# Last 512-row tile of the second feed-forward phase finished in four blocks of 128 rows

### What is the reference?

```python
def _layernorm(h, gamma, beta):
    mu = jnp.mean(h, axis=-1, keepdims=True)
    var = jnp.var(h, axis=-1, keepdims=True)
    return (h - mu) * jax.lax.rsqrt(var + EPS) * gamma + beta

def ffn(x, ...):
    x_mixed = _mix(x, mix_kernel)
    h = jnp.einsum('bsd,pdm->bspm', x_mixed, W1) + b1
    stacked_paths = jnp.einsum('bspm,pmd->bspd', h, W2) + b2
    scores = jnp.tanh(x_mixed @ Wo1 + bo1) @ Wo2 + bo2
    weights = jax.nn.one_hot(jnp.argmax(scores, axis=-1), 9)
    collapsed = jnp.einsum('bspd,bsp->bsd', stacked_paths, weights)
    return _layernorm(x + collapsed, gamma, beta)

x = x + 0.5 * ffn(_layernorm(x), ...)
x = x + attention(_layernorm(x), ...)
x = x + 0.5 * ffn(_layernorm(x), ...)
```

### What does the change do?

The last tile of the second phase (tile 15) takes other routines. TensorE computes it block by block: all five chunks of 128 rows into a bank of its own (banks 6, 7, 0, 1), then the next block. Result, squares, scale, scaling and residual sum are done for each block, with semaphores of their own, and each block is stored by a DMA of its own. VectorE's order becomes: result of tile 14, results of blocks 0 to 2, scaling and residual sum of tile 14, result of block 3, then scaling and residual sum of blocks 0 to 3. TensorE now waits for all of the tile's hidden chunks before the first block. GpSimd adds `beta` for tile 15 ahead of the scale of tile 14 (in both phases), and works out four scales of one column each where it had one of four columns.

```diff
--- before.py
+++ after.py
@@ -212,6 +212,9 @@
         o_psum, y_done, sq_done, r_eps, r_rstd = (sem("o_psum"), sem("y_done"), sem("sq_done"), sem("r_eps"),
                                                   sem("r_rstd"))
         scaled_done, xb_done, x1_done, stored = sem("scaled_done"), sem("xb_done"), sem("x1_done"), sem("stored")
+        last_psum, last_y, last_sq, last_eps = sem("last_psum"), sem("last_y"), sem("last_sq"), sem("last_eps")
+        last_rstd, last_scaled, last_added = sem("last_rstd"), sem("last_scaled"), sem("last_added")
+        last_stored = [sem(f"last_stored{u}") for u in range(SUB)]
 
         a_hi, a_lo, aT_psum, aT_hi, aT_lo = sem("a_hi"), sem("a_lo"), sem("aT_psum"), sem("aT_hi"), sem("aT_lo")
         q_psum, q_hi_done, spare_free = sem("q_psum"), sem("q_hi_done"), [sem("spare_free0"), sem("spare_free1")]
@@ -306,6 +309,7 @@
         last_banks = PS[:, 4:6, :]
 
         AHEAD_ROWS = 2
+        ROW_BANKS = (6, 7, 0, 1)
 
         def over_steps(eng, step):
 
@@ -375,6 +379,10 @@
         def left_over(ph, t):
 
             return ph == 0 and t >= NTT - 2
+
+        def by_rows(ph, t):
+
+            return ph == 1 and t == NTT - 1
 
         def turns():
             return range(-STATS, NTT + 1)
@@ -477,6 +485,12 @@
                         sp.wait_ge(stored, 16 * g)
                     sp.dma_start(dram_tile(dst, t), rows4(n_rows(t))).then_inc(stored, 16)
 
+                def store_by_rows(t):
+                    for u in range(SUB):
+                        sp.wait_ge(last_added, u + 1)
+                        sp.dma_start(dram_tile(dst, t)[:, u, :],
+                                     cols(n_rows(t), u * D, D)).then_inc(last_stored[u], 16)
+
                 for t in range(NT) if ph == 0 else ():
                     load_rows(t)
                     if t == 2:
@@ -486,7 +500,9 @@
                         spread(t + ROUTE)
                     if ph == 0 and t == 1:
                         load_attention_weights()
-                    if on(t - 1):
+                    if on(t - 1) and by_rows(ph, t - 1):
+                        store_by_rows(t - 1)
+                    elif on(t - 1):
                         store(t - 1)
                         if ph == 1 and t == 1:
                             sp.wait_ge(x2_stored, 16 * NTT + 1)
@@ -554,7 +570,9 @@
             for b in range(B):
                 attention(b)
             ffn(1, x2_t, out_t)
-            sp.wait_ge(stored, 16 * 2 * NTT)
+            sp.wait_ge(stored, 16 * (2 * NTT - 1))
+            for u in range(SUB):
+                sp.wait_ge(last_stored[u], 16)
 
         @block.gpsimd
         def _(pool):
@@ -612,10 +630,24 @@
                     g.tensor_tensor(rows4(x_rows(t)), rows4(x_rows(t)),
                                     beta_b[:, :].unsqueeze(1).to_broadcast([P, SUB, D]), ALU.add).then_inc(xb_done, 1)
 
+                def row_scales():
+                    pool.wait_ge(scaled_done, 2 * NTT - 1)
+                    for u in range(SUB):
+                        pool.wait_ge(last_sq, u + 1)
+                        g.tensor_scalar(y_var[:, u:u + 1], y_sq[:, u:u + 1], 1.0 / D, EPS, ALU.mult, ALU.add)\
+                            .then_inc(last_eps, 1)
+                        pool.wait_ge(last_eps, u + 1)
+                        g.tensor_tensor(y_rstd[:, u:u + 1], y_var[:, u:u + 1], half[:, u:u + 1], ALU.pow)\
+                            .then_inc(last_rstd, 1)
+
                 def turn(t):
-                    if on(t - 1):
+                    if t == NTT - 1:
+                        residual(t)
+                    if on(t - 1) and by_rows(ph, t - 1):
+                        row_scales()
+                    elif on(t - 1):
                         result_scale(t - 1)
-                    if on(t):
+                    if on(t) and t < NTT - 1:
                         residual(t)
                     if on(t + STATS) and not early(ph, t + STATS):
                         k = use(ph, t + STATS)
@@ -862,6 +894,34 @@
                     v.scalar_tensor_tensor(out=n_rows(t), in0=out_banks(t).rearrange("p a b -> p (a b)"),
                                            scalar=1.0 / (XS * WS), in1=n_rows(t), op0=ALU.mult, op1=ALU.add)\
                         .then_inc(y_done, 1)
+
+                def row_result(t, u):
+
+                    dve.wait_ge(last_psum, u + 1)
+                    at = cols(n_rows(t), u * D, D)
+                    v.scalar_tensor_tensor(out=at, in0=PS[:, ROW_BANKS[u], 0:D],
+                                           scalar=1.0 / (XS * WS), in1=at, op0=ALU.mult, op1=ALU.add)\
+                        .then_inc(last_y, 1)
+
+                def row_added(t, u):
+
+                    at = cols(n_rows(t), u * D, D)
+                    dve.wait_ge(last_rstd, u + 1)
+                    v.scalar_tensor_tensor(out=at, in0=at, scalar=y_rstd[:, u:u + 1], in1=gamma_b[:, :],
+                                           op0=ALU.mult, op1=ALU.mult).then_inc(last_scaled, 1)
+                    dve.wait_ge(last_scaled, u + 1)
+                    v.tensor_tensor(at, at, cols(x_rows(t), u * D, D), ALU.add).then_inc(last_added, 1)
+
+                def last_turns(t):
+                    result(t - 1)
+                    for u in range(SUB - 1):
+                        row_result(t, u)
+                    result_scaled(ph, t - 1)
+                    result_added(ph, t - 1)
+                    row_result(t, SUB - 1)
+                    dve.wait_ge(xb_done, use(ph, t) + 1)
+                    for u in range(SUB):
+                        row_added(t, u)
 
                 def added_sums(t):
 
@@ -975,8 +1035,10 @@
                     if ph == 0 and t == FOLD:
                         fold_offsets()
 
-                for t in turns():
+                for t in turns() if ph == 0 else turns()[:-2]:
                     turn(t)
+                if ph == 1:
+                    last_turns(NTT - 1)
 
             def attention(b):
                 s_last = b * NT - 1
@@ -1307,6 +1369,14 @@
                     ins = a.activation(cols(square, u * D, D), cols(n_rows(t), u * D, D), ACT.Square, accum_out=y_sq[:, u:u + 1])
                 ins.then_inc(sq_done, 1)
 
+            def row_squares(t):
+
+                act.wait_ge(r_eps, use(1, t))
+                for u in range(SUB):
+                    act.wait_ge(last_y, u + 1)
+                    a.activation(cols(square, u * D, D), cols(n_rows(t), u * D, D), ACT.Square,
+                                 accum_out=y_sq[:, u:u + 1]).then_inc(last_sq, 1)
+
             def first_key_rows(t):
 
                 act.wait_ge(f_scaled, t + 1)
@@ -1394,7 +1464,9 @@
                     if ph == 0 and t == NTT - 1:
                         first_key_rows(0)
                         first_key_rows(1)
-                    if last and not (ph == 0 and t == NTT):
+                    if last and by_rows(ph, t - 1):
+                        row_squares(t - 1)
+                    elif last and not (ph == 0 and t == NTT):
                         squares(ph, t - 1)
                     if rows_on(ph, t + ROWS):
                         normalised(ph, t + ROWS)
@@ -1745,7 +1817,24 @@
                     if c == HC - 1:
                         ins.then_inc(o_psum, 1)
 
+                def path_by_rows(t):
+                    g = use(ph, t)
+                    pe.wait_ge(nT_done, g + 1)
+                    pe.wait_ge(hlo_done, groups_before(ph, t) + len(GROUPS) - 1)
+                    pe.wait_ge(hm_done, HC * g + HC)
+                    for u in range(SUB):
+                        dst = PS[:, ROW_BANKS[u], 0:D]
+                        for c in range(LAST):
+                            split_product(dst, [((cols(chunk(hhi, t, c), u * P, P), cols(chunk(hlo, t, c), u * P, P)),
+                                                 (w2_hi[:, c, :], w2_lo[:, c, :]))],
+                                          c == 0, False, skip=True)
+                        t_.matmul(dst, cols(masked_chunk(t, LAST), u * P, P), w2_last[:, :], start=False, stop=True,
+                                  skip_group_check=True).then_inc(last_psum, 1)
+
                 def turn(t):
+                    if by_rows(ph, t):
+                        path_by_rows(t)
+                        return
                     here, second, choose = on(t), on(t + HIDDEN), on(t + ROUTE)
                     if ph == 0 and t == 0:
                         pe.wait_ge(w2_ready, 1)
```

### Where does the old version spend its time?

How to read it: one execution, slowest core, us unless ns; L and a number is a source line. 1 busy time by engine, 2 the same in 40 slices (tenths; PEclk the granted TensorE clock), 3 DMA queues, 4 the chain that set the end, 5 groups by cost and what they waited for, 6 DMA issues and landing times.

```text
span 1442.5 us, 24659 instructions
## 1 busy us (share of the span) xinstructions
PE 1335.2 (93%) x7700; PEld 772.8 (54%) x7700; DVE 1181.9 (82%) x2326; ACT 922.6 (64%) x1717; POOL 328.1 (23%) x359
## 2 busy tenths in 40 slices
PE   3999998898999999999898999999998879999995
PEld 2567766664455454545354455454544346777764
DVE  5999999887787787778877778787778768989986
ACT  5666765366566766566875666767666866667641
POOL 2254543442010000130020101000310004545422
PEclk9899999999999999999999999999999989999998
DMA  5243333310010000002100010000102212333221
GB/s 159 52 126 108 98 119 93 93 44 31 30 45 16 29 15 15 28 17 74 45 15 30 30 45 15 29 30 1 44 1 90 72 32 60 114 107 99 91 81 59
DMA packets 86985, 82.18 MB, mean 57 GB/s; under 512 B 8539, under 2 KB 86884, under 8 KB 86884
## 3 DMA queue, kind: packets, MB, share of 16 engines
q1 hardware_dynamic: 86884, 80.91, 18.7%
HBM read 55.43 MB, written 25.46 MB: 56 GB/s over the span
## 4 chain that ended last, share of the span: by engine, by line
PE 62%; DVE 17%; issue 9%; ACT 7%; POOL 2%; DMA 1%; DVEq 0%; ACTq 0%; POOLq 0%; SPq 0%
PE PS L1641 56%; DVE R L1051 2%; DVE R L1045 2%; PE PS L1739 2%; PE PS L1649 2%; DVE run_max L1039 2%; ACT R L1481 2%; ACT R L1485 1%; DVE x_st L1073 1%; PE PS L1710 1%; DMA R<-in_L_attn_x 1%; DVE R L821 1%; POOL R L612 1%; DVE R L908 1%; ACT R L1440 1%
## 5 line engine op out<-in xcount | busy, mean ns | idle before, releaser
L1641 PE MATMUL PS<-R 128*128 128x512 f16 (+3 forms) x3456 | 720.4, 363 | 35.3 <-DVE R L1051 27.1
L1641 PEld LDWEIGHTS PS<-R 128*128 128x128 f16 (+1 forms) x3456 | 327.1, 98 | 395.3 <-DVE R L1051 53.4
L1051 DVE TENSOR_TENSOR R<-R 128x512 f16<-128x512 f32 (+3 forms) x288 | 188.8, 655 | 96.9 <-ACT R L1485 95.2
L1472 ACT ACTIVATE R<-PS 128x512 f32 (+5 forms) x288 | 160.3, 558 | 157.8 <-PE PS L1641 157.7
L1481 ACT ACTIVATE R<-R 128x512 f32<-128x512 f32 (+4 forms) x288 | 169.6, 589 | 56.0 <-DVE R L1045 55.2
L1641 PE MATMUL PS<-R,w_hi 128*128 128x512 f16 x640 | 196.6, 390 | 4.3 <-DVE R L805 4.3
L1641 PE MATMUL PS<-w_hi,R 128*128 128x256 f16 x1024 | 188.2, 273 | 10.9 <-DVE R L862 10.9
L1485 ACT ACTIVATE R<-R 128x512 f16<-128x512 f32 (+3 forms) x288 | 171.1, 594 | 26.7 <-ACT R L1481 0.4
L1039 DVE TENSOR_TENSOR run_max<-run_max,R 128x512 f32<-128x512 f32 (+3 forms) x272 | 180.8, 665 | 8.4 <-DVE run_max L1039 1.7
L1045 DVE TENSOR_TENSOR R<-R,max_row 128x512 f32<-128x512 f32 (+4 forms) x288 | 186.9, 649 | 0.5 <-ACT max_row L1549 0.5
L579 POOL TENSOR_SCALAR veps<-mv 128x4 f32<-128x4 f32 x48 | 16.4, 342 | 648.0 <-issue 376.9
(11 more groups left out here) (124 smaller groups left out, 1749.9 us busy)
## 6 DMA issues: line engine op xcount, KB each, us to landing
R<-x_scratch SPq DMA_DIRECT2D x48, 512.0 KB, 4.1
x_scratch<-R SPq DMA_DIRECT2D x32, 512.0 KB, 3.2
R<-oh_scratch SPq DMA_DIRECT2D x32, 320.0 KB
R<-in_L_attn_x SPq DMA_DIRECT2D x16, 512.0 KB, 5.6
R<-oh_scratch SPq DMA_DIRECT2D x32, 256.0 KB
out<-R SPq DMA_DIRECT2D x16, 512.0 KB, 3.1
R<-in_L_ffn_W SPq DMA_DIRECT2D x2, 288.0 KB
R<-in_L_ffn_W SPq DMA_DIRECT2D x1, 512.0 KB
```

What stands on the lines that cost most here:

```text
L1051: v.tensor_tensor(p_lo[:, i * TT + lo:(i + 1) * TT], pf[:, (i % 2) * TT + lo:(i % 2 + 1) * TT], p_hi[:, i * TT + lo:(i + 1) * TT], ALU.sub ...
L1472: a.activation(cols(ring, ring_m + i * TT + lo, TT - lo), ps_s[:, i, lo:], ACT.Abs, scale=1.0 / (QS * XS * D ** 0.5)).then_inc(abs_done, 1)
L1641: ins = t_.matmul(dst, w, xx, start=start and n == 0, stop=stop and n == last, skip_group_check=skip)
```

### How fast was the old version?

| | us |
|---|---|
| time, median of 3 runs | 1445.7 (1445.36 to 1446.14) |
| time of the profiled execution | 1444.34 |
| its span | 1442.5 |
| TensorE busy | 1335.2 (93% of the span) |
| VectorE busy | 1181.9 (82%) |
| ScalarE busy | 922.6 (64%) |
| GpSimd busy | 328.1 (23%) |
| TensorE after 1428 us from the span's start | 0.0 of 15 |

### Did it help?

Change in run time: -0.26%.

The changed kernel takes 1441.1 us (median of 9 runs) against 1445.1 us for the kernel before (9 runs beside it). The ratio is 0.9974, 95% interval 0.9964 to 0.9985: about 3.8 us less, between 2.2 and 5.2.

A forecast was written before the change was run, and what follows sets the result against it. The prediction took the serial chain on small engines after TensorE's last tile to bound the tail: 3.5 us saved there plus about 1 us from the smaller last store, 4.5 us, takes 1445.7 to 1441.2 us, range 1439.6 to 1443.0.

The forecast's parts named there:

- The way to the other side: In the tail: moved pass stalls VectorE 2.1 us, scales and stores cost more, chain saves under 2 us; time 1444 us.

### Why was the prediction right?

The forecast was 4.5 us less (1441.2 us). Measured were 1441.1 us at a ratio of 0.9974, about 3.8 us less. The absolute time fits better than the saving, and that is luck: the kernel before, measured beside it, came out 0.6 us lower (1445.07) than the 1445.7 from which the forecast started. What follows goes by the tail, the time from the start of VectorE's result of tile 13 to the span's end: 29.73 us where it was 33.96, that is 4.23 less.

The main cause: the serial chain behind TensorE's last matmuls now runs block by block, beside them. From TensorE's end to VectorE's last sum it took 11.4 us before and 6.8 after, and TensorE ends 1.4 us later for it. With the blocks alone, and GpSimd's order as before, the tail was 30.82 us, 3.14 of the 4.23: 2.1 us in the chain and 1.1 by the smaller last store (with one 512 KB store put back in the whole change the tail was 30.85 us). GpSimd's order brings the other 1.09; without blocks it brings 1.40. Below, times of after are put on before's scale by taking off the 3.03 us by which that execution came late to the tail.

The mechanism was the forecast one. Two of its parts were not as described: how the scales fill their time (3), and how much of VectorE's wait the collision explains. The prediction says that VectorE takes tile 15's result at 1431.79, 4.0 us after TensorE's end, because tile 14's scaling was slowed beside GpSimd's pass. In the kernel before with only GpSimd's order changed that scaling took 1.68 us, and the result still started 2.5 us after TensorE's end, because tile 14's scaling and sum stand ahead of it in VectorE's list. So the collision made 1.5 of the 4.0 us.

1. TensorE was to end near 1429.3 us instead of 1427.8, 1 us for waiting for all hidden chunks and 0.5 for a slowed VectorE pass. It ended at 1429.22. The split was a little off. With blocks alone TensorE ended 20.07 us after the start of tile 13's result, against 19.26 before, so the wait costs 0.8 us; the slowed pass brings that to 20.68, 0.6 us more. That pass was stretched by 1.5 us (1.21 to 2.70), but VectorE had idled 0.79 us for TensorE right behind it, which took up about half.

2. Tile 14's scaling was to follow block 2's result and to take 1.67 us without the collision, to 1429.5. It took 1.66, to 1429.51. With the blocks but GpSimd's pass left beside it, the first of the four scalings alone took 2.13 us where 0.47 is usual.

3. Four scales in series, held until then, at up to 1.33 us each, were to end near 1434.8. They took 5.42 us, a mean of 1.35, and ended at 1435.02. The end came out, but not for the reason given, and that is luck. The 1.33 us were the price of a scale of four columns. A scale of one column is cheaper by itself: its power took 0.54 us at its shortest (in the changed kernel with the block scales in a tile of their own, so that they don't wait for tile 14's scaling), where the four-column one takes 1.02, and a whole one took 0.91 us from start to start, so that four would take about 3.6 us (an estimate from these). The other 1.8 us is put down to VectorE: the eight instructions took 1.9 us more in sum than at their shortest, and the long ones are those beside its passes. The first power took 1.39 us beside VectorE's sum of tile 14, one of the passes that were to hide under the scales at no cost, and GpSimd's small multiply took 0.48 us beside a block's scaling where it takes 0.19 at its shortest. The remark that cheaper one-column scales would give another 0.8 us missed this: they are cheaper, but not in this company. The scales did set the end: in that kernel without the wait the tail was 28.29 us, 1.44 less.

4. The last scaling and sum were to take 0.9 us, to 1435.7. They took 0.93 (1438.09 to 1439.02), which is 1435.99 on before's scale.

5. The smaller last store was to save about 1 us, a term for which the prediction names no row. The time from the last sum to the end fell from 3.33 to 2.28 us, and with one store it was 3.39. In the last 18 us of the kernel before the 512 KB stores took a median of 2.9 us from issue to landing, and in the changed kernel those of 128 KB took 1.7.

6. The way to the other side was a full 2.1 us stall ahead of TensorE's start and dear scales and stores, with the chain saving under 2 us. The stall was 1.5 us, 0.6 of it reached TensorE, and the chain saved 3.2.

Steps 1 to 3 turn on one behaviour: in these traces a pass of one of the two engines, VectorE with two SBUF inputs and GpSimd, is held until the other's ends rather than run at reduced speed. The subtraction that took 2.70 us in the changed kernel ended at 1421.63. GpSimd's two passes, 4.66 us from 1415.88, had ended at 1420.54, and 1.09 us is about the subtraction's own length of 1.21. With the blocks but GpSimd's pass beside tile 14's scaling, the stretched scaling ended 0.29 us after that pass; its own length is 0.47, so the fit is rough there. The other way, GpSimd's first power ended at 1434.29, 0.40 us after VectorE's sum. The other three powers ended 0.40 or 0.41 us after the VectorE scaling or sum that was under way when they started.

The Trainium skill states the rule in "SBUF — State Buffer", section "Who interferes with whom": a VectorE instruction with two SBUF inputs contends with a GpSimd one that reads SBUF, while one with a single SBUF input does not. The traces agree: a VectorE pass of 128x256 that read PSUM and one SBUF tile took 0.42 us inside GpSimd's 2.36 us pass, as it does alone. The same page of the Trainium skill, section "SBUF: two separate sides", says that whichever of the two starts first has the shared ports for its whole instruction. For the long passes the traces agree. For GpSimd's one-column instructions the measurement differs: in the kernel whose block scales don't wait, a VectorE scaling that started at 1434.06, inside a GpSimd power running from 1433.94 to 1434.48, took its usual 0.48 us, and no VectorE pass in the changed kernel's tail was stretched by more than 0.03 us beside them. Why the short ones don't hold VectorE is not shown.

### What carries over to other kernels?

At the end of a program nothing fills the waits of a chain over several engines, so cutting the last tile into blocks pays even if TensorE starts it later: with the blocks alone TensorE ended 0.8 us later, and the tail was still 3.1 us shorter, 1.1 of it by the smaller last store. Moving an elementwise pass to a quieter place pays only the difference between what it blocks in the old place and in the new one: here a 2.1 us stall became one of 1.5 us, of which 0.6 counted, and the tail got 1.1 us (with blocks) to 1.4 us (without) shorter. After such a change look for the wait that now releases the chain: one 4-column tile shared by two tiles' scales held GpSimd back and cost 1.4 us.

### What did the runs show of the hardware beyond what was expected?

- Small GpSimd instructions lose several times their length beside VectorE. The multiply of one column took 0.19 us at its shortest, 0.48 beside a 0.48 us scaling, and 1.28 us beside VectorE's 1.23 us sum; the two stretched ones ended 0.04 to 0.05 us after VectorE's pass. The stretching goes one way: VectorE's passes kept their length to within 0.03 us. Where both start within 0.02 us of each other it can also stay away: beside the 1.25 us sum of the changed kernel the multiply took 0.19.
- A GpSimd power of one column took 0.54 us at its shortest and one of four columns 1.02, so four separate ones cost at least twice one common one.
- Executions of the same kernel spread over more than 3 us (1443.84 to 1447.37 in 25 runs of the kernel before). In the traces that reached the tail late, part of the delay lay at one place of the first phase, where the granted clock was 0.57 to 0.58 over 4 us (the changed kernel, the same with one store, and the same with block scales that don't wait for tile 14's scaling), while the kernel before, the one with GpSimd's order alone and the one with the blocks alone had 1.00 there. TensorE had been idle for 3.6 us just ahead of that place in all six traces. What decides this is open; the tail, measured from a fixed instruction, is free of it (granted clock 1.00 from 1408 to 1428 us in all six traces).
